# Issuing the stores of the convolution results from another engine's queue

**Profiler page.** How to read it: one execution, slowest core, us unless ns; L and a number is a source line. 1 busy time by engine, 2 the same in 40 slices (tenths; PEclk the granted TensorE clock), 3 DMA queues, 4 the chain that set the end, 5 groups by cost and what they waited for, 6 DMA issues and landing times. The chain is left out here.

```text
span 2658.6 us, 34527 instructions
## 1 busy us (share of the span) xinstructions
PE 2024.2 (76%) x10208; PEld 1223.7 (46%) x10208; DVE 1501.1 (56%) x2687; ACT 850.1 (32%) x1540; POOL 934.5 (35%) x977
## 2 busy tenths in 40 slices
PE   4984899999898899898888321477777878777755
PEld 3752444454454455445444321255555545555533
DVE  2443566658788678786778544244444444444433
ACT  2531111122222232222222211255555545555510
POOL 5000000002424233431443566155556565555530
PEclk6986999999999999899999555689889898989965
DMA  6667877777877777777674321566666666666548
GB/s 208 156 145 179 196 175 191 188 195 189 199 193 180 207 190 199 201 183 203 182 198 112 86 62 35 167 197 196 199 188 202 205 189 199 185 201 197 163 126 270
DMA packets 291481, 474.18 MB, mean 178 GB/s; under 512 B 120156, under 2 KB 196059, under 8 KB 268327
## 3 DMA queue, kind: packets, MB, share of 16 engines
q1 hardware_dynamic: 260071, 441.41, 61.7%
q0 software_dynamic: 28832, 30.65, 4.0%
q10 hardware_dynamic: 2400, 0.01, 0.1%
HBM read 392.67 MB, written 81.93 MB: 179 GB/s over the span
## 5 line engine op out<-in xcount | busy, mean ns | idle before, releaser
L950 POOL DMA_INDIRECT token_rows<-gate_rows,gate_index x392 | 412.5, 1052 | 1029.5 <-DVE gate_index L1263 916.7
L1475 POOL DMA_INDIRECT mixed<-exp_mix,exp_xt x474 | 481.4, 1016 | 420.0 <-DVE exp_mix L1613 280.7
L1143 DVE TENSOR_TENSOR prod<-z_ps,r_all 119x896 f32<-119x896 f32 x512 | 543.2, 1084 | 126.9 <-PE z_ps L1056 86.9
L1060 PE MATMUL z_ps<-xq,band 112*119 112x448 f32 x1024 | 462.6, 588 | 118.7 <-DVE prod L1143 85.4
L1542 PE MATMUL exp_h_ps<-exp_tok,exp_pack 128*128 128x384 f32 x1264 | 289.2, 375 | 135.7 <-DVE exp_tok L1592 108.3
L1498 ACT ACTIVATE exp_hid<-exp_h_ps,exp_pack 128x384 f32<-128x384 f32 x632 | 340.5, 578 | 102.2 <-remote 52.8
L1542 PEld LDWEIGHTS exp_h_ps<-exp_tok,exp_pack 128*128 128x128 f32 x1264 | 233.2, 203 | 237.4 <-DVE exp_tok L1592 138.0
L1060 PEld LDWEIGHTS z_ps<-xq,band 112*119 112x119 f32 x1024 | 186.2, 192 | 337.2 <-issue 223.7
L1592 DVE CAST exp_tok<-exp_x_ps 128x384 fp32r<-128x384 f32 x158 | 88.1, 558 | 376.9 <-remote 223.7
L1554 PE MATMUL exp_y_ps<-exp_hid,exp_pack 128*64 128x384 f32 x1264 | 258.7, 533 | 0.0
L1073 PE MATMUL o_ps<-prod,pick 119*32 119x448 f32 x2048 | 253.7, 591 | 0.7 <-DVE prod L1143 0.3
(11 more groups left out here) (194 smaller groups left out, 2130.0 us busy)
## 6 DMA issues: line engine op xcount, KB each, us to landing
xq<-xs SPq DMA_DIRECT2D x192, 896.0 KB
exp_pack<-packs SPq DMA_DIRECT2D x316, 321.5 KB
exp_xt<-token_rows SPq DMA_DIRECT2D x158, 120.0 KB
xs<-xpad SPq DMA_DIRECT2D x32, 448.0 KB, 5.7
xin<-in_x_dram SPq DMA_DIRECT2D x8, 1568.0 KB, 11.2
co<-ob SPq DMA_DIRECT2D x512, 24.5 KB
merge_yt<-mixed SPq DMA_DIRECT2D x28, 448.0 KB, 4.9
mixed<-exp_mix,exp_xt POOLq DMA_INDIRECT x474
```

Of the source, the lines that this page charges most:

```text
L950: pool.indirect_dma_start(out=token_rows[:, :], out_offset=bass.IndirectOffsetOnAxis(ap=index[b % RR][:, j:j + 1], axis=0), in_=rows[b % R ...
L1060: mm = nc.tensor.matmul(zt, band[t % BR][rows_in, at:at + MF], maps, start=True, stop=True)
L1143: nc.vector.tensor_tensor(prod[(NU * t + u) % PR][:, :, :].rearrange("p m (d x) -> p m d x", d=D), z_ps[(NU * t + u) % 3][0:MF, :, 0:CN].r ...
L1475: pool.indirect_dma_start(out=mixed[:, :], out_offset=bass.IndirectOffsetOnAxis(ap=xt[t % XT][:, j, ROW_ID:ROW_ID + 1].bitcast(U32), axis= ...
```

**Timings so far.**

- median of 3 runs: 2651.91 us (2647.36 to 2653.56)
- the profiled execution's own time, span: 2660.43 us, 2658.6 us
- busy: PE, DVE, ACT, POOL: 2024.2, 1501.1, 850.1, 934.5 us
- conv steps: first and last eviction of a result (L982): 257.4 and 1457.2 us
- 700 to 900 us: PE, DVE, ACT busy: 175.87, 154.82, 49.95 us
- 700 to 900 us: DMA share, GB/s: 0.75, 192
- ob to co, L893: x512, 24.5 KB each
- maps, L880: x192, 896 KB each

**Computes.**

```python
def conv(x, w1, b1, gamma, beta, w2, b2):      # x: (16, 64, 56, 56), K = 7, G = 16, d = 4
    r = relu(batchnorm(einsum('bchw,oc->bohw', x, w1) + b1))
    ker = einsum('bchw,oc->bohw', r, w2) + b2   # a 7x7 filter for each pixel and group
    for i in range(K):
        for j in range(K):
            xs = xp[:, :, i:i + h, j:j + w].reshape(b, G, d, h, w)
            out = out + xs * ker[:, :, i * K + j][:, :, None, :, :]
    return out.reshape(b, c, h, w)

x = x + conv(ln_c(x), ...)                      # the conv stage leaves its result in DRAM, co
t = to_tokens(x)
t = t + ffn(ln_t(t), ...)                       # 8 experts, the top 2 of a gate, GELU
x = from_tokens(t)
```

**Change tried.** The function that stores a step's result moves from SyncE's program to ScalarE's. SyncE called it for step t-2 behind the loads of step t; ScalarE calls it for step t-1 right behind the eviction of that step, ahead of the splits for step t+1. Source, destination, sizes and the semaphore that the store raises stay.

```diff
         @block.sync
...
-            def store(t):
-                s, par = quarter_of(t)
-                g = t % G
-                sp.wait_ge(ob_done, t + 1)
-                for q in range(CH):
-                    for i in range(2):
-                        dst = co[2 * (2 * q + i) + par, D * g:D * (g + 1), HALF_ROWS * s:HALF_ROWS * (s + 1), :]
-                        sp.dma_start(dst.rearrange("d h w -> h d w"),
-                                     ob[t % 2][32 * q:32 * q + HALF_ROWS, :]
-                                     .rearrange("p (d i w) -> p d i w", d=D, i=2)[:, :, i, :]).then_inc(ob_out[t % 2], 16)
...
-                if 0 <= t - 2 < STEPS:
-                    store(t - 2)
                 if t in chunk_at:
                     load_chunk(chunk_at[t])
...
         @block.scalar
...
+            def store(t):
+                s, par = quarter_of(t)
+                g = t % G
+                act.wait_ge(ob_done, t + 1)
+                for q in range(CH):
+                    for i in range(2):
+                        dst = co[2 * (2 * q + i) + par, D * g:D * (g + 1), HALF_ROWS * s:HALF_ROWS * (s + 1), :]
+                        act.dma_start(dst.rearrange("d h w -> h d w"),
+                                     ob[t % 2][32 * q:32 * q + HALF_ROWS, :]
+                                     .rearrange("p (d i w) -> p d i w", d=D, i=2)[:, :, i, :]).then_inc(ob_out[t % 2], 16)
...
             for t in range(LAST):
                 if 1 <= t <= STEPS:
                     evacuate(t - 1)
+                    store(t - 1)
```

**Outcome.** The kernel now needs 1.0% more time.

The changed kernel took 2676.52 us, median of 10 runs (2663.7 to 2690.1), beside 2651.93 us of the kernel before in 10 runs of the same session. The ratio is 1.0102, with a 95% interval of 1.0077 to 1.0128; times by ratio (about 27 us here) and by the two medians (24.6 us) differ a little.

What follows compares the result with a forecast made beforehand. PE and VectorE were taken to follow each other closely, with VectorE standing behind ScalarE and DMA about three quarters busy. The sum was 2652 + 39 - 3 = 2688 us, between 2625 and 2750 us.

Steps and rivals of the forecast that it cites:

- 50.1 us in a window: VectorE's wait behind ScalarE for the gate's standard deviation, read from the rows before the change: 50.1 us.
- The issue costs ScalarE 3.5 us a step: ScalarE, between eviction and split: issuing eight store DMAs adds 3.52 us in each step.
- The loads are issued 7.8 us earlier: SyncE: without its stop at the store, the loads of step t+2 start about 7.8 us earlier.
- ScalarE's wait for its maps goes, and that pays back 2.1 us of the issue: ScalarE ahead of its split: nearly all of the 114.5 us window wait, 2.1 us a step, should go.
- the credit to the earlier loads: ScalarE's split: 2.1 us a step set against the issue, for the wait that earlier loads should remove.
- 3.5 - 2.1: Steps with a deviation: issue less the removed wait for maps, 1.4 us of delay each.
- 28 steps: Steps in which ScalarE makes the gate's deviation: 1.4 us each, 39 us in all.
- The 3 us that the sum took off: The last term of the sum, 2652 + 39 - 3 us.
- The other 36 steps come out even: Steps without a deviation: the loads' gain and the issue counted as even, give or take 1 us a step.
- the step that the forecast took as its example: Step where VectorE's subtraction ran at 823.4 us and the split would now end at 824.2 us.
- The rival, faster because the earlier loads pay: Issue hidden or cheaper on ScalarE, earlier loads remove waits for data: about 2610 us; chance of faster 0.22.

**Why the forecast of a slowdown was right, and where its sum was not.**

**The main cause.** The kernel became slower because ScalarE now issues eight stores in each of 64 steps, 4.1 us a step, between the eviction of a result and everything else that it does, and because VectorE waits for two of those things: the split of the next maps and filters, and the gate's standard deviation in the steps that have one. In the 20 steps with a store and a deviation, the split started 5.21 us behind the eviction in place of 3.69, and the deviation ended at 8.66 us in place of 7.15. VectorE's idle time ahead of the deviation's use, with what the rows put down to "issue", rose from 120.4 to 135.6 us (the forecast had named 50.1 us in a window, and left out 57.8 us under "issue"), that ahead of the two subtractions that use the split from 87.3 to 114.9 us, and that ahead of its products fell by 9.2 us: 33.6 us in all, and the steps grew by 34 us (timed over the whole kernel, 1.0% or 27 us).

This is shown by moving one call at a time. With the stores moved behind the deviation, still on ScalarE's queue, the kernel took 0.9907 of the time of the kernel before, against 1.0102 for the change. With the stores between the splits and the deviation it took 0.9969. With the deviation ahead of the stores, and all else as changed, it took 2652.6 us beside 2708.7 us of the changed one on the same chip, and VectorE's wait for the deviation fell from 135.0 to 10.3 us.

How the loss divides between the two waits stays open. Counted from eviction to eviction, 28.4 of the 34 us lie in the steps with a deviation; counted between the ends of VectorE's subtractions, 9.2 us do, and 21.9 us lie in the other steps of the gate. No run put off one of the two alone against the kernel before.

TensorE's clock does not explain it: the two profiled executions were granted 0.860 and 0.861 on average. Between 600 and 1300 us it was 0.94 and 0.92, but the matmuls of the maps that are not split took 588 ns before and 591 ns after, over the whole run.

**"The issue costs ScalarE 3.5 us a step": right, somewhat small.** 3.52 us was read from SyncE's row. On ScalarE's queue it was 264.1 us in all, 4.1 us a step, and the steps between 700 and 860 us took 3.45 to 5.26 us.

**"The loads are issued 7.8 us earlier": right.** They went out 0.7 us ahead of the step's first matmul in place of 7.8 us behind it.

**"ScalarE's wait for its maps goes, and that pays back 2.1 us of the issue": the wait went, for another reason.** It fell from 114.5 to 4.3 us between 300 and 1350 us, and from 136.3 to 11.4 us in the whole run. But with the stores moved behind the deviation and the loads as early as in the changed kernel, 91.6 us of it remained: most of it is gone from the rows only because the issue covers it. With SyncE made to stop for the eviction again (its loads some 5 us ahead of those of the kernel before, but later than in the changed kernel), 6.9 us remained, the deviation came at 8.51 us and the kernel took 1.0137 of the time before, beside 1.0116 with early loads. The time until the maps have landed and the issue run side by side behind the eviction, and the split comes at the later of their two ends. The step that failed is the credit to the earlier loads; by the estimate from the starts of the splits before, they are worth some 0.2 us a step behind the issue and not 2.1.

The difference 3.5 - 2.1 was nevertheless close to the true delay: the split was delayed by 5.21 - 3.69 = 1.52 us in these steps, where 1.4 us was forecast. In part that follows, because a wait that is covered drops out of the sum just as one that is removed. In part it is luck, because both terms were too small by about half a microsecond: the issue took 4.1 us and not 3.5, and the wait for maps in these 20 steps was 2.5 us and not 2.1, the mean of all steps of the window. That the steps grew by 1.42 us holds only from eviction to eviction.

**"28 steps": mis-sized.** The gate makes 28 deviations, but seven of them come after the last step of the convolution, where there is nothing to store, and one more with the last result. Only 20 of the steps measured carry both, and 20 x 1.4 is 28 us; 28 x 1.4 was 39 us. The forecast of 2688 us, 36 us more than before, was too high by about as much (measured: 25 to 27 us more). The 3 us that the sum took off for the other steps had no row behind them.

**"The other 36 steps come out even": only by one yardstick.** From eviction to eviction the 42 others grew by 0.14 us on average (5.8 us in all). But VectorE did not reach the subtraction late enough. In the step that the forecast took as its example it went on at 823.40 us without a wait; in the changed kernel it waited 1.22 us, until 825.84 us. Between the ends of its subtractions the 26 intervals of the gate without a deviation grew by 0.84 us each, 21.9 us in all. The wait ahead of the maps' subtraction stayed nearly the same (52.8 and 50.2 us between 300 and 1350 us, in 18 and then 35 steps), and a new one came right ahead of it, for the high part of the band: 47.7 us in the whole run, from 16.4. The forecast named no wait for the band.

**The rival, faster because the earlier loads pay (2610 us).** It fell for this change. (Half of the 114.5 us off 2652 would be 2595 us, not 2610.) What it needed can be had: with the stores out of the way of the deviation the kernel took 0.991 of the time before, twice. That gain was not separated into the part of the loads and the part of ScalarE's order. Letting SyncE keep the stores, one iteration later, gave 0.9962 (0.9926 to 0.9999), but its stores then took 11.52 us to issue behind the loads in a step looked at.

**That a second queue crowds the DMA engines** is not the cause: the same transfers on the same two queues ran in 0.9907 and in 1.0116 of the time before, by the place of one call.

The Trainium skill, "DMA: Bandwidth & Descriptors", section "Issuing engines are not separate DMA queues", says that DMAs of all issuing engines interleave on the same 16 DMA engines, and that spreading them saves only the sequencer's time to issue. The trace agrees: between 600 and 1300 us the rate was 193 GB/s before and 188 GB/s after. The Trainium skill, in the same section, calls that time usually small beside the DMA itself. No row here gives how long the stores' transfers took; the time to issue them was 4.1 us a step, ahead of work that VectorE waited for.

**What to carry to other kernels.**

A DMA that is moved to a compute engine's queue can cost that engine its issue time, here half a microsecond each, even though the page of the profile counts none of it as busy (ScalarE: 850.1 us before, 849.4 after). Put it behind the instructions that another engine waits for, and behind a long one of its own, under which it can be issued. A wait and a cost that begin at the same event do not add and subtract: take the later end, and count only the steps in which both occur. Where engines overlap across steps, check a step's length by two yardsticks before putting a loss down to one kind of step.

**What the runs showed of the hardware that was not expected.**

- Issue overlapped execution on the same engine: 3.57 us of stores started 0.2 us into a split of 1.90 us, and two stores were issued under a table load of 1.28 us.
- The issue row of a DMA measures the queue too. The same eight stores took 3.52 us in one step and 11.52 us right behind 2.7 MB of loads; single loads of maps took 0.97 us in one step and 9.12 us in another of the changed kernel. A load that takes so long to issue isn't early, which fits the 91.6 us of waiting that early loads left; that this is its cause was not tested.
